# Node stages of a graph network: rounds written out and column halves interleaved on TensorE

**Trace summary.** How to read it: one execution, slowest core, us unless ns; L and a number is a source line. 1 busy time by engine, 2 the same in 40 slices (tenths; PEclk the granted TensorE clock), 3 DMA queues, 4 the chain that set the end, 5 groups by cost and what they waited for, 6 DMA issues and landing times. The chain is left out here.

```text
span 6751.0 us, 151143 instructions
## 1 busy us (share of the span) xinstructions
PE 5096.2 (75%) x39221; PEld 4322.6 (64%) x39221; DVE 4892.8 (72%) x17817; ACT 2126.4 (31%) x5377; POOL 3570.8 (53%) x3508
## 2 busy tenths in 40 slices
PE   3998999735555557677777727849999999999664
PEld 2777777524444444566666514549999999999553
DVE  4888888555555652677777567769999999999665
ACT  1000000110000000000000007838888888888200
POOL 1777777257777750577777400026666666666200
PEclk8999999866666666799999865579999999999898
DMA  1333333112222220122222213324444444444343
GB/s 52 86 87 85 87 88 86 29 49 62 62 63 63 63 49 5 52 66 66 66 66 66 41 52 88 84 76 129 129 128 128 128 128 128 129 128 129 110 154 97
DMA packets 405002, 571.18 MB, mean 85 GB/s; under 512 B 110481, under 2 KB 246218, under 8 KB 404830
## 3 DMA queue, kind: packets, MB, share of 16 engines
q1 hardware_dynamic: 244766, 287.21, 14.9%
q0 software_dynamic: 143872, 255.90, 13.8%
q10 hardware_dynamic: 16320, 27.59, 1.2%
HBM read 497.49 MB, written 72.78 MB: 84 GB/s over the span
## 5 line engine op out<-in xcount | busy, mean ns | idle before, releaser
L557 POOL DMA_INDIRECT e_rows<-table_dram,e_idx x1632 | 1597.8, 979 | 548.8 <-issue 507.1
L1997 POOL DMA_INDIRECT message_rows_dram<-x_row,x_pidx x816 | 846.8, 1038 | 690.0 <-ACT x_row L2091 489.9
L770 POOL DMA_INDIRECT e_rows<-table_dram,e_idx x816 | 818.9, 1004 | 248.4 <-issue 246.6
L2054 PE MATMUL bank<-x_w,x_hid 128*128 128x128 f32 x6528 | 831.9, 276 | 5.8 <-ACT x_hid L2099 5.8
L2054 PEld LDWEIGHTS bank<-x_w,x_hid 128*128 128x128 f32 x6528 | 811.8, 192 | 24.6 <-ACT x_hid L2099 6.3
L813 PE MATMUL bank<-e_rows,e_hot 128*128 128x160 f32 x1632 | 435.9, 437 | 514.1 <-DMA e_rows<-table_dram,e_idx 254.9
L627 PE MATMUL bank<-e_hot,e_prod_v 128*96 128x96 f32 x4896 | 790.2, 271 | 0.0
L622 PE MATMUL bank<-e_hot,e_prod_s 128*128 128x128 f32 x3264 | 718.8, 303 | 67.0 <-DVE l_acc_x L690 43.8
L577 ACT ACTIVATE e_hid<-bank 128x256 f32<-128x256 f32 x408 | 156.3, 383 | 1940.3 <-PE bank L600 1937.0
L669 DVE TENSOR_TENSOR e_prod_s<-bank,e_rows 128x128 f32<-128x128 f32 x1632 | 462.8, 284 | 360.5 <-DMA e_rows<-table_dram,e_idx 359.7
L813 PEld LDWEIGHTS bank<-e_rows,e_hot 128*128 128x128 f32 x1632 | 366.7, 287 | 551.7 <-issue 281.1
(11 more groups left out here) (400 smaller groups left out, 9907.9 us busy)
## 6 DMA issues: line engine op xcount, KB each, us to landing
x_ea<-in_attr64T SPq DMA_DIRECT2D x408, 128.0 KB
x_scaled<-attn_rows_dram SPq DMA_DIRECT2D x408, 128.0 KB
e_rows<-table_dram,e_idx POOLq DMA_INDIRECT x2448
a_row<-message_rows_dram ACTq DMA_DIRECT2D x204, 132.0 KB, 3.0
a_row<-message_rows_dram SPq DMA_DIRECT2D x204, 132.0 KB, 2.6
e_attr<-in_attr64T SPq DMA_DIRECT2D x408, 64.0 KB
g_wide<-low_rows_dram SPq DMA_DIRECT2D x204, 128.0 KB, 2.9
x_attn_wide<-attn_rows_dram SPq DMA_DIRECT2D x408, 64.0 KB
```

Source lines behind the costliest of these rows:

```text
L557: nc.gpsimd.indirect_dma_start(rows[:, k.h4, j, :], None, t.table, bass.IndirectOffsetOnAxis(ap=idx[:, k.h4, j:j + 1], axis=0)).then_inc(r ...
L770: nc.gpsimd.indirect_dma_start(rows[:, k.h4, j, :], None, t.table, bass.IndirectOffsetOnAxis(ap=idx[:, k.h4, j:j + 1], axis=0)).then_inc(r ...
L1997: nc.gpsimd.indirect_dma_start(a.rows, bass.IndirectOffsetOnAxis(ap=pidx[:, k.h2, j:j + 1], axis=0), row[:, k.h2, j, :], None).then_inc(se ...
L2054: nc.tensor.matmul(o[:, s * O:(s + 1) * O], hid[:, s, c, e], w2[:, s, c, :], start=(j % 2 == 0 and s == 0 and c == 0), stop=False, skip_gr ...
```

**Old kernel.**

| what | value |
| --- | --- |
| time, median of 3 runs (lowest to highest) | 6765.67 us (6762.26 to 6780.24) |
| the profiled execution: its time, its span | 6752.76 us, 6751.0 us |
| PE busy, DVE busy, POOL busy, ACT busy over the span | 5096.2, 4892.8, 3570.8, 2126.4 us |
| node stage of layer 0: first mixing product, start of the last sigmoid | at 1257.39, at 1323.91 us |
| node stage of layer 1: first mixing product, last VectorE addition | at 2510.49, at 2636.80 us |
| node stage of layer 2: first mixing product, start of the last copy | at 3831.97, at 3881.18 us |
| granted clock over the span | 0.861 |

**Computes.**

```python
# per edge
out0 = C0 * (ss * e0 @ W1 + dot * INV3 @ W2)
p3 = (ss @ W3)[:, :, None] * e1[:, None, :] * INV3
p4 = jnp.einsum('eui,uw->ewi', vv * e0[:, :, None], W4) * INV3
p5 = jnp.einsum('eui,uw->ewi', jnp.cross(vv, e1[:, None, :]), W5) * INV6
out1 = C1 * (p3 + p4 + p5)
m = jnp.concatenate([out0, out1.reshape(-1, 3 * MUL1)], axis=1)
# per node
m_agg = jax.ops.segment_sum(m, dst, num_segments=n)
hs = m_agg[:, :MUL0] @ Ws * LIN_S
hv = jnp.einsum('nui,uw->nwi', m_agg[:, MUL0:].reshape(n, MUL1, 3), Wv) * LIN_V
return x + jax.nn.relu(jnp.concatenate([hs, hv.reshape(n, 3 * MUL1)], axis=1))
```

**Patch.** The five rounds of both node stages are written out (VectorE's loop in `finish_gated` stays a loop). `sT` and `vT` get two copies each, used in turn. TensorE mixes both halves of round 0, and then, per round, the first half of the next round, the transposes or second products of this one, and the second half of the next. ScalarE copies a half as soon as that half is mixed, and each half is signalled singly. In layer 1 the scalar accumulator, `sT` and the weights used with them are taken 96 partitions high instead of 64; the spare partitions of `sT` are set to zero once, those of the accumulator are zeroed with it.

```diff
--- before.py
+++ after.py
@@ -867,7 +867,7 @@
                     return nc.vector.tensor_tensor(dst, dst, src, ALU.add)
 
                 add(acc.V[:, :, w], o[0:96, 0:4 * WIN].rearrange("p (k w) -> p k w", k=4))
-                add(acc.S[:, :, w], o[0:64, 4 * WIN:8 * WIN].rearrange("p (k w) -> p k w", k=4)).then_inc(
+                add(acc.S[0:64, :, w], o[0:64, 4 * WIN:8 * WIN].rearrange("p (k w) -> p k w", k=4)).then_inc(
                     S["added"], 1)
 
             def step(at):
@@ -916,8 +916,8 @@
     srows = 65 if rot else 96
     with ExitStack() as ctx:
         sb = lambda n, s, d=F32: core.sb(f"{name}_{n}", s, d, ctx)
-        sT = sb("sT", [96, NB * P])
-        vT = sb("vT", [96, NB * P])
+        sT = sb("sT", [96, 2, NB * P])
+        vT = sb("vT", [96, 2, NB * P])
         pre = sb("pre", [P, NB, 192])
         sig = sb("sig", [P, NB, 96])
         tmp = sb("tmp", [P, NB, 96])
@@ -931,42 +931,55 @@
         with nc.Block() as block:
             @block.tensor
             def _(pe):
-                pe.sem_inc(S["turned"], 1)
-                with pe.Fori(0, NI) as i:
-                    pe.wait_ge(S["mixed_copied"], i + 1)
-                    for q in range(2):
-                        c = ds(i * NB * P + q * half, half)
-                        nc.tensor.matmul(s_ps[q][0:srows, 0:half], weights[:, 0, 0:srows], acc.A[:, 0, c], start=True,
-                                         stop=False)
-                        nc.tensor.matmul(s_ps[q][0:srows, 0:half], weights[0:96, 1, 0:srows], acc.C[:, c],
-                                         start=False, stop=True)
-                        terms = [(weights[:, 2 + k, :], acc.A[:, k, c]) for k in range(3)]
-                        terms.append((weights[0:96, 5, :], acc.B[:, c]))
-                        if not rot:
-                            terms += [(weights[0:96, 6 + k, :], acc.X[:, k, c]) for k in range(3)]
-                        for m, (a, b) in enumerate(terms):
-                            last = nc.tensor.matmul(v_ps[q][0:96, 0:half], a, b, start=m == 0,
-                                                    stop=m == len(terms) - 1)
+                def mix(i, q):
+                    c = slice(i * NB * P + q * half, i * NB * P + q * half + half)
+                    if i:
+                        pe.wait_ge(S["mixed_copied"], (i - 1) * 2 + q + 1)
+                    nc.tensor.matmul(s_ps[q][0:srows, 0:half], weights[:, 0, 0:srows], acc.A[:, 0, c], start=True,
+                                     stop=False)
+                    nc.tensor.matmul(s_ps[q][0:srows, 0:half], weights[0:96, 1, 0:srows], acc.C[:, c],
+                                     start=False, stop=True)
+                    terms = [(weights[:, 2 + k, :], acc.A[:, k, c]) for k in range(3)]
+                    terms.append((weights[0:96, 5, :], acc.B[:, c]))
+                    if not rot:
+                        terms += [(weights[0:96, 6 + k, :], acc.X[:, k, c]) for k in range(3)]
+                    for m, (a, b) in enumerate(terms):
+                        last = nc.tensor.matmul(v_ps[q][0:96, 0:half], a, b, start=m == 0,
+                                                stop=m == len(terms) - 1)
                     last.then_inc(S["mixed"], 1)
-                    pe.wait_ge(S["mixed_copied"], i + 2)
-
+
+                def turn(i):
+                    pe.wait_ge(S["mixed_copied"], i * 2 + 2)
                     pe.wait_ge(S["pre"], i + 1)
                     for u in range(NB):
-                        nc.tensor.transpose(out[u][:, 0:srows], sT[0:srows, u * P:(u + 1) * P],
+                        nc.tensor.transpose(out[u][:, 0:srows], sT[0:srows, i % 2, u * P:(u + 1) * P],
                                             t.ident[0:srows, 0:srows])
-                        last = nc.tensor.transpose(out[u][:, 96:192], vT[:, u * P:(u + 1) * P], t.ident[0:96, 0:96])
+                        last = nc.tensor.transpose(out[u][:, 96:192], vT[:, i % 2, u * P:(u + 1) * P],
+                                                   t.ident[0:96, 0:96])
                     last.then_inc(S["turned"], 1)
+
+                mix(0, 0)
+                mix(0, 1)
+                for i in range(NI):
+                    if i + 1 < NI:
+                        mix(i + 1, 0)
+                    turn(i)
+                    if i + 1 < NI:
+                        mix(i + 1, 1)
 
             @block.scalar
             def _(act):
-                act.sem_inc(S["mixed_copied"], 1)
-                with act.Fori(0, NI) as i:
-                    act.wait_ge(S["mixed"], i + 1)
-                    act.wait_ge(S["turned"], i + 1)
+                def copies(i):
                     for q in range(2):
-                        nc.scalar.copy(sT[0:srows, q * half:(q + 1) * half], s_ps[q][0:srows, 0:half])
-                        last = nc.scalar.copy(vT[:, q * half:(q + 1) * half], v_ps[q][0:96, 0:half])
-                    last.then_inc(S["mixed_copied"], 1)
+                        act.wait_ge(S["mixed"], i * 2 + q + 1)
+                        if i > 1 and q == 0:
+                            act.wait_ge(S["turned"], i - 1)
+                        nc.scalar.copy(sT[0:srows, i % 2, q * half:(q + 1) * half], s_ps[q][0:srows, 0:half])
+                        nc.scalar.copy(vT[:, i % 2, q * half:(q + 1) * half],
+                                       v_ps[q][0:96, 0:half]).then_inc(S["mixed_copied"], 1)
+
+                for i in range(NI):
+                    copies(i)
                     if not rot:
                         act.wait_ge(S["pre"], i + 2)
                         act.wait_ge(S["used"], i + 1)
@@ -977,7 +990,7 @@
                 dve.sem_inc(S["pre"], 1)
                 dve.sem_inc(S["used"], 1)
                 with dve.Fori(0, NI) as i:
-                    dve.wait_ge(S["turned"], i + 2)
+                    dve.wait_ge(S["turned"], i + 1)
                     for u in range(NB):
                         tile = i * NB + u
                         a = t.attr[:, ds(tile, 1)]
@@ -1056,11 +1069,11 @@
 def finish_product(core, t, name, acc, weights, hR):
 
     nc = core.nc
-    S = {n: core.sem(f"{name}_{n}") for n in ("mixed", "mixed_copied", "out", "tmp", "used")}
+    S = {n: core.sem(f"{name}_{n}") for n in ("mixed", "mixed_copied", "out", "tmp", "used", "spare_rows")}
     with ExitStack() as ctx:
         sb = lambda n, s, d=F32: core.sb(f"{name}_{n}", s, d, ctx)
-        sT = sb("sT", [64, NB * P])
-        vT = sb("vT", [96, NB * P])
+        sT = sb("sT", [96, 2, NB * P])
+        vT = sb("vT", [96, 2, NB * P])
         tmp = sb("tmp", [P, NB, D])
         half = NB * P // 2
         s_ps = [core.bank[0], core.bank[1]]
@@ -1070,59 +1083,70 @@
 
         @block.tensor
         def _(pe):
-            pe.sem_inc(S["out"], 1)
-            with pe.Fori(0, NI) as i:
-                pe.wait_ge(S["mixed_copied"], i + 1)
-                for q in range(2):
-                    c = ds(i * NB * P + q * half, half)
-                    terms = [(weights[0:96, 5 + k, :], acc.V[:, 1 + k, c]) for k in range(3)]
-                    terms.append((weights[0:64, 0, :], acc.S[:, 0, c]))
-                    for m, (a, b) in enumerate(terms):
-                        nc.tensor.matmul(s_ps[q][0:96, 0:half], a, b, start=m == 0, stop=m == len(terms) - 1)
-                    terms = [(weights[0:64, 1 + k, :], acc.S[:, 1 + k, c]) for k in range(3)]
-                    terms.append((weights[0:96, 4, :], acc.V[:, 0, c]))
-                    terms += [(weights[0:96, 8 + k, :], acc.V[:, 1 + k, c]) for k in range(3)]
-                    for m, (a, b) in enumerate(terms):
-                        last = nc.tensor.matmul(v_ps[q][0:96, 0:half], a, b, start=m == 0, stop=m == len(terms) - 1)
+            def mix(i, q):
+                c = slice(i * NB * P + q * half, i * NB * P + q * half + half)
+                if i:
+                    pe.wait_ge(S["mixed_copied"], (i - 1) * 2 + q + 1)
+                terms = [(weights[0:96, 5 + k, :], acc.V[:, 1 + k, c]) for k in range(3)]
+                terms.append((weights[0:96, 0, :], acc.S[:, 0, c]))
+                for m, (a, b) in enumerate(terms):
+                    nc.tensor.matmul(s_ps[q][0:96, 0:half], a, b, start=m == 0, stop=m == len(terms) - 1)
+                terms = [(weights[0:96, 1 + k, :], acc.S[:, 1 + k, c]) for k in range(3)]
+                terms.append((weights[0:96, 4, :], acc.V[:, 0, c]))
+                terms += [(weights[0:96, 8 + k, :], acc.V[:, 1 + k, c]) for k in range(3)]
+                for m, (a, b) in enumerate(terms):
+                    last = nc.tensor.matmul(v_ps[q][0:96, 0:half], a, b, start=m == 0, stop=m == len(terms) - 1)
                 last.then_inc(S["mixed"], 1)
-                pe.wait_ge(S["mixed_copied"], i + 2)
-
-                pe.wait_ge(S["tmp"], i + 1)
+
+            def second(i):
+                pe.wait_ge(S["mixed_copied"], i * 2 + 2)
+                if i:
```

(51 more changed lines are left out.)

**Outcome.** Change in run time: -1.1%.

The kernel after the change takes 6700.19 us (median of 6 runs, 6685.36 to 6703.5) where the kernel before takes 6769.5 us (median of 6, 6762.26 to 6780.24). The ratio is 0.9893, 95% interval 0.988 to 0.9907: faster by 72 us (63 to 81 us, the ratio times 6769.5).

The account below looks back on a forecast made before the run. The prediction took TensorE to bound the node stages. Savings of 20 us (copies), 17 (switches), 20 (layer 1's clock) and 3 (layer 2's) sum to 60, less 2 for ScalarE's order: 6708 us, 8 times in 10 within 6690 to 6736.

Parts of the forecast that it names:

- What bounds the stages: Node stages: TensorE bounds the kernel where the change acts, so what it saves there comes off the total.
- The waits for the four copies: Node stages, 15 rounds: TensorE's 1.48 us wait for ScalarE's last copy gets filled, except in last rounds; about 20 us.
- The switches between 64 and 96 partitions: Layer 1: 96 partitions throughout save 1.5 us in the mixing and 2 us in second products per round; 17 us.
- The clock, predicted 20 us in layer 1: Layer 1: without waits or switches TensorE stays at full clock once up, halving 10 us of later rounds' mixing; 20 us.
- The clock in layers 0 and 2: Layer 2's slow rounds would match its fast ones, 3 us; layer 0, denser, already stays at full clock through waits.
- The reason given for the clock: Layer 1: TensorE's clock falls from 1.00 to 0.50 behind each wait and its thin second products.
- The deduction of 2 us for ScalarE's order in layer 0: Layer 0: the sigmoid stands ahead of the next copies on ScalarE, so 2 us come off the saving.
- The way to a slower kernel: Three node stages: TensorE, never pausing, gets half clock; some 70 us more, 6835 us; slower by over 0.3%: chance 0.03.

**Why the prediction was right, and where its terms were wrong.**

The prediction was 6708 us (6690 to 6736), faster by 58 us; measured were 6700.19 us and 72 us. The main cause of the outcome is layer 1's node stage, 50.6 of the 72.3 us that the three node stages lost, and in it TensorE's clock: over its products the granted clock rose from a mean of 0.70 (of 2.4 GHz; the two levels are 1.2 and 2.4 GHz) to 0.95, some 32 us.

**What bounds the stages: held.** TensorE's work set their length, and what it saved came off the total: the stages' savings sum to 72.3 us, the timed ratio gives 72 (63 to 81).

**The waits for the four copies, predicted 20 us: held.** With the old order put back in layer 1 and all else changed, a round at full clock took 15.79 us where the change takes 14.05, so the new order is worth 1.74 us a round; layer 2's rounds went from 8.9 to 7.21 us and layer 0's from 12.24 to 10.53, 1.7 us each. With 0.65 us for a last round (a wait of 1.48 that became 0.83), that is 3 x (4 x 1.7 + 0.65), about 22 us.

**The switches between 64 and 96 partitions, predicted 17 us: the term was mis-sized.** With only the 64 partitions put back in layer 1, a round at full clock took 16.29 us instead of 14.05: 2.24 us, 11 us in five rounds. Both halves' mixing took 12.61 us with the switches and 11.85 without, 0.8 us where the prediction had 1.5; the second products took 3.68 instead of 2.20 us, 1.5 where it had 2. Both of its prices came from stretches in which the clock was at half or fell to it. In the mixing it went by a weight load that waits 0.92 us instead of 0.25; even at half clock that overstates a switch, as half a mixing of 22 products with two switches took 12.2 us there, where 22 products at 0.53 us would take 11.7 (an estimate from the steps between loads of one height), some 0.3 us a switch. Its 4.4 us of second products held the fall of the clock as well. At full clock the loads in the mixing of the kernel before wait 0.47 us at a switch:

```profile
2524.60 0.24 PEld L1081 LDWEIGHTS bank<-l_acc_s,w_post 64*96 64x96 f32 x2 [0.47 <-issue]
...
2526.92 1.86 PEld L1086 LDWEIGHTS bank<-l_acc_v,w_post 96*96 96x96 f32 x8 [0.47 <-issue]
```

The Trainium skill, page "TensorEngine Tiling (Array Packing)", section Key Properties, says that changing the tiling mode drains TensorE, and its section When to Use Tiling puts a contraction of 64 into 2x row tiling. The traces agree in the mixing at full clock, where idle time stands before the weight loads at a switch and not where all have 96 partitions; in the second products no idle time shows, only longer steps.

**The clock, predicted 20 us in layer 1: right in kind, mis-sized.** In layer 1, 50.6 us less the order (4 x 1.74 + 0.65, 7.6) less the switches (11.2) leaves some 32 us. A second way agrees: with a mean clock of 0.70 over 125 us, 75 us were at the half level, and with 0.95 over 75.1 us, 7.5 us; half of such time is lost, 37.5 against 3.8 us. The prediction counted 10 us of slow mixing in each of four rounds. In the trace of the kernel before the clock was down for 14 to 17 us a time, since it fell already in the second products and came back late (2533 to 2547, 2557 to 2574, 2584 to 2598, 2608 to 2622), for 12 us at the stage's start, and again at the end. The switches are what kept it down so long: with 96 partitions throughout and the old order, a fall lasted 7 us, and the start 5 us.

**The clock in layers 0 and 2, predicted 3 us in layer 2 and nothing in layer 0: the size came out, the premise did not.** Between the profiles before and after, two rounds of layer 2 lost a fall of the clock, 2 x 1.7 us. But the prediction took from one profile that layer 0, being denser, keeps its clock through such waits and that layer 2 does not. With the rounds written out and the old order kept, layer 0 had two rounds with a fall (13.9 us instead of 12.24) and layer 2 none. So both stages were exposed with the old order, and which of them paid was a draw. With the new order the clock, once up, fell in no round of either stage in any of the four profiles of kernels that have it (rounds of 10.53 and 7.21 us), against 4 falls in the two profiles with the old order.

**The reason given for the clock was only partly tested by the outcome, and held in the experiments.** The prediction blamed waits and switches together. With the waits alone in layer 1 the clock fell in two of the first four rounds (mean 0.88, 15.79 us for a round without a fall, 19.1 us with one); with the switches alone, and a wait only in the last round, it fell in the third and the fourth (mean 0.78, 16.29 us against 22.85); with both, as before, in every round of three profiled executions; with neither, only in the last products, in one. What decides which rounds fall stays open: rounds of the same instructions did and did not. The Trainium skill, page "TensorE: Matmul & The Clock Gate", section What's actually happening, says that the throttled state is the default and that activity releases it. The traces agree with that direction, since the densest version held the clock longest; yet in the version with switches and no wait TensorE shows as busy for all of the 32 us before the fall, so busy time in a profile did not tell what held the clock.

**The deduction of 2 us for ScalarE's order in layer 0: did not occur.** The sigmoid stands before the next half's copies, as said, but nobody waited for them. Timeline of ScalarE in the kernel after:

```profile
1273.11 0.60 ACT L986 ACTIVATE f_sig<-f_pre 128x480 f32<-128x480 f32 x1 [5.56 <-DVE f_pre L1004]
1273.62 0.40 ACT L977 COPY f_sT<-bank 96x320 f32<-96x320 f32 x1
1273.93 0.42 ACT L978 COPY f_vT<-bank 96x320 f32<-96x320 f32 x1
```

The copies end at 1274.35, and TensorE wants those banks at 1275.84, when its current half is mixed. Written out, the rounds also need no activation table load between sigmoid and copy (1.28 us each in the loop).

**The way to a slower kernel, half the clock throughout because TensorE never pauses: did not occur.** The clock was up for all rounds but the start and the last products. Writing the rounds out was not what helped: with that alone the kernel took 0.9995 of the time before (0.9982 to 1.0008).

In sum: order 22, switches 11, clock 32 and 3, together 68 of 72 us; layer 1's clock is what its stage left over, so only layers 0 and 2 leave a rest, at the starts and ends of their stages. That the total came within 14 us of the forecast saving is in part luck: 6 us too much for the switches stood against 12 too little for the clock.

**What to carry to other kernels.**

Price a gap on TensorE by what it does to the clock behind it, not by its length: in layer 1 waits and switches were worth 19 us at full clock and 32 us more through the clock. Look for products of fewer partitions among fuller ones; padding them with zeros to one height took 37.5 us off this stage without the reordering, and the reordering alone 24.2 (one profiled execution each; by whole-kernel times 42 and 31 us, with intervals that overlap). Padding did so partly by halving what a fall of the clock costs, 3.3 instead of 6.6 us. Do not conclude from one profile that a stage keeps its clock: another execution of the same order can show the fall there. And read a price from rows at the clock at which the new kernel will run.

**What the runs showed that was not expected.**

- TensorE's clock fell to 0.50 in a stretch where the profile shows no idle time on it: 32 us busy of 32, second products alternating between 64 and 96 partitions. It did so in two rounds and not in the two before.
- With a wait of 1.48 us in every round of the same work, rounds took 15.79, 19.12, 19.16 and 15.79 us: the clock fell behind some waits and not behind others. A single trace of such a kernel shows one draw: with neither part of the change in it, layer 1's stage took 137.85 us in one execution and 140.62 in another, and the falls outside layer 1 stood in layer 2 in the kernel before and in layer 0 when its rounds were written out.
- Once down, the clock stayed down for 7 us where all products of layer 1 had 96 partitions and for 14 to 17 us where some had 64.
- ScalarE had 11 activation table loads between 1250 and 1330 us in the kernel before, where layer 0's rounds are a loop (busy 22.95 us from 1256 to 1330), and 2 in the kernel after (busy 11.33 us in the stage). With the rounds written out and nothing else changed it had 1, and a round of layer 0 without a fall of the clock took 12.24 us as in the loop.
